# Buffer starts at multiples of 512 bytes, and another order for the last four quads of a split-product feed-forward kernel

### What is the reference?

```python
mod = (silu(c) @ wmod).reshape(8, 6, 1, 512)          # sa, ca, ga, sb, cb, gb
h = layernorm(x) * (1 + ca) + sa
xx = shift(h)                                          # the token before
k, v, r = (mix(h, xx, m) @ W.T for m, W in (...))      # 512 x 512 each
x = x + ga * ((sigmoid(r) * wkv(w, u, k, v)) @ Wo.T)
h = layernorm(x) * (1 + cb) + sb
y = gelu(h[:2048] @ w1) @ w2                           # 512 -> 4096 -> 512
x[:2048] += gb * (ew[:, 0] + ew[:, 1]) * y             # ga, gb kept away from zero
```

### Which lines change?

It does three things. Pads put the starts of the large buffers at multiples of 512 bytes, and small tensors are moved to make that fit. The last four quads go g14 p0, g15 p0, g14 p1, g15 p1, with buffers of their own for group 15 of the second weight matrix and for the gate. The scaling of half 0 follows from that one quad earlier, the early part of tiles 12 to 15 is done ahead of the last quad's product, and the adds of tiles 0 to 11 go one tile to a DMA.

```diff
+        def line_start(name):
+            base = -(-nc.sbuf_base // 32) * 32
+            pad = -base % 512
+            if pad:
+                sb(name, [P, pad // 4])
+            return base + pad
-        yT_at = nc.sbuf_base
+        yT_at = line_start("yT_pad")
...
-        bn6 = sb("bn6", [P, TT_, 6])
...
-        state_at = nc.sbuf_base
+        state_at = line_start("state_pad")
...
-        xin_at = nc.sbuf_base
+        per["siluT"] = sb("siluT", [P, CT, B])
+        bn6 = sb("bn6", [P, TT_, 6])
...
+        xin_at = line_start("xin_pad")
         xin = sb("xin", [P, 2, TT_, C])
-        hT_at = nc.sbuf_base
+        hT_at = line_start("hT_pad")
         hT = sb("hT", [P, CT, ST + 1])
-        mix_at = -(-nc.sbuf_base // 32) * 32
+        mix_at = line_start("mix_pad")
...
+        w2_lo_second = sb("w2_lo_second", [P, C], F32R)
         y_first = sb("y_first", [P, TT_, C])
...
+        w2_last_hi = at("w2_last_hi", [P, FT, C], w_at + 36 * KB, F32R)
+        w2_last_lo = at("w2_last_lo", [P, FT, C], w_at + 40 * KB, F32R)
+        f_gate = at("ffn_gate", [P, PAIRS, C], w_at + 44 * KB)
-        f_gate = w2raw
...
-            sp.wait_ge(w2lo_ready, GROUPS * 2)
+            sp.wait_ge(p4_in_psum, QUADS - 2)
             (the two gate loads)
-            sp.wait_ge(p4_in_psum, QUADS - 1)
             sp.dma_start(x1[:], rows[:, LATE:TOKT]).then_inc(x1_loaded, 16)
...
-            for n in range(0, LATE, 2):
-                pool.wait_ge(scaled_ready, n + 2)
-                pool.dma_start(rows[:, n:n + 2], (...two tiles...), accum_op=ALU.add).then_inc(out_added, 16)
+            for n in range(LATE):
+                pool.wait_ge(scaled_ready, n + 1)
+                pool.dma_start(rows[:, n], y[n], accum_op=ALU.add).then_inc(out_added, 16)
...
             (ScalarE, turn)
-                    if j % 2 == 1:
-                        w2_leading(it * 2 + j // 2)
+                    if j == 1 or j == 3 and not last:
+                        w2_leading(it * 2 + j // 2, w2_hi)
+                    if last and j == 2:
+                        act.wait_ge(p4_in_psum, QUADS - 2)
+                        w2_leading(GROUPS - 1, w2_last_hi)
...
             (TensorE, turn)
-                    n, p = it * 4 + j, j % 2
-                    q, g = j // 2, it * 2 + j // 2
+                    n, h = it * 4 + j, j % 2
+                    q, p = (j % 2, j // 2) if last else (j // 2, j % 2)
+                    g = it * 2 + q
...
             (VectorE, turn and after it)
-                    end = last and j == 3
+                    end = last and j == 2
+                    p, since = 1 - q, n - 3
+                    if last and j:
+                        p, since = j // 3, (None, n - 3, n - 2, n - 4)[j]
...
+                        if last and j == 3:
+                            early_finish(t - 4)
+                            early_residual(t - 4)
             over_turns(dve, turn)
             for t in range(TT_):
-                early_finish(t)
-                accumulate(QUADS - 1, 1, t, True)
+                accumulate(QUADS - 1, 1, t, True, QUADS - 2)
                 scale(QUADS - 1, 1, t)
-                early_residual(t)
```

More of the change, by code:

```diff
@@ L90, in network @@
         e1, ha = state_bufs[:, 0], state_bufs[:, 1]
-        xin_at = nc.sbuf_base
+        per["siluT"] = sb("siluT", [P, CT, B])
+        bn6 = sb("bn6", [P, TT_, 6])
+        mv = sb("mv", [P, TT_, 2])
+        lnv = sb("lnv", [P, TT_])
+        rstd = sb("rstd", [P, TT_])
+        nmr = sb("nmr", [P, TT_])
+        mod = sb("mod", [P, 2, CT])
+        xin_at = line_start("xin_pad")
         xin = sb("xin", [P, 2, TT_, C])
-        hT_at = nc.sbuf_base
+        hT_at = line_start("hT_pad")
         hT = sb("hT", [P, CT, ST + 1])
-        mix_at = -(-nc.sbuf_base // 32) * 32
+        f_bn6 = sb("ffn_bn6", [P, TOKT, 6])
+        f_lnv = sb("ffn_lnv", [P, TOKT])
+        mix_at = line_start("mix_pad")
         mix_hi = sb("mix_hi", [P, SPLIT, CT, ST], F32R)
@@ L103, in network @@
         per["wT_lo"] = sb("wT_lo", [P, SPLIT, CT, C], F32R)
+        w2_lo_second = sb("w2_lo_second", [P, C], F32R)
         y_first = sb("y_first", [P, TT_, C])
-        f_bn6 = sb("ffn_bn6", [P, TOKT, 6])
         f_mv = sb("ffn_mv", [P, TOKT, 2])
-        f_lnv = sb("ffn_lnv", [P, TOKT])
         f_rstd = sb("ffn_rstd", [P, TOKT])
@@ L111, in network @@
         wsum = sb("wsum", [P, TOKT])
-        w2_lo_second = sb("w2_lo_second", [P, C], F32R)
         B11, B21, T2, T3, B22, T1, N4 = range(7)
@@ L489, in _ @@
                 pool.wait_ge(out_stored[half], (step + 2) * 16)
-            for n in range(0, LATE, 2):
-                pool.wait_ge(scaled_ready, n + 2)
-                pool.dma_start(rows[:, n:n + 2], (y_first[:, n:n + 2] if n < TT_ else y_rest[:, n - TT_:n - TT_ + 2]), accum_op=ALU.add).then_inc(out_added, 16)
-            pool.wait_ge(out_added, LATE // 2 * 16)
+            for n in range(LATE):
+                pool.wait_ge(scaled_ready, n + 1)
+                pool.dma_start(rows[:, n], y[n], accum_op=ALU.add).then_inc(out_added, 16)
+            pool.wait_ge(out_added, LATE * 16)
         @block.scalar
@@ L550, in w1_leading, with w2_leading @@
                     nc.scalar.activation(w1q_hi[q][:, a - 1:z - 1], w1q[q][:, a:z], ACT.Copy).then_inc(w1hi_ready, 1)
-            def w2_leading(g):
+            def w2_leading(g, dest):
                 act.wait_ge(w2_loaded, g * 16 + 16)
                 for f in range(FT):
-                    nc.scalar.activation(w2_hi[:, f], w2raw[:, f], ACT.Copy).then_inc(w2hi_ready, 1)
+                    nc.scalar.activation(dest[:, f], w2raw[:, f], ACT.Copy).then_inc(w2hi_ready, 1)
             def take_p1(n, q, old):
@@ L771, in _ @@
             gelu(0, 0, 1)
-            w2_leading(0)
+            w2_leading(0, w2_hi)
             gelu(0, 0, 2)
@@ L858, in first_p34, with second_product @@
                 product(2, A22, N4, p, q).then_inc(p4_in_psum, 1)
-            def second_product(n, g, q, ts, old):
+            def second_product(n, g, q, ts, old, last_group=False):
+                whi, wlo = w2_hi, (w2_lo[0][:], w2_lo[1][:])
+                if last_group:
+                    whi, wlo = w2_last_hi, (w2_last_lo[:, 0], w2_last_lo[:, 1])
                 pe.wait_ge(hlo_ready, n * 4 + 4)
@@ L872, in second_product @@
                         hi, lo = hq_hi[q][:, f, l, tok], hq_lo[q][:, f, l, tok]
-                        nc.tensor.matmul(down[t % 4], hi, w2_hi[:, f], start=(f == 0), stop=False)
-                        nc.tensor.matmul(down[t % 4], hi, w2_lo[f][:], start=False, stop=False)
-                        last = nc.tensor.matmul(down[t % 4], lo, w2_hi[:, f], start=False, stop=(f == FT - 1))
+                        nc.tensor.matmul(down[t % 4], hi, whi[:, f], start=(f == 0), stop=False)
+                        nc.tensor.matmul(down[t % 4], hi, wlo[f], start=False, stop=False)
+                        last = nc.tensor.matmul(down[t % 4], lo, whi[:, f], start=False, stop=(f == FT - 1))
                     last.then_inc(y_in_psum, 1)
@@ L1094, in turn @@
                 for j in range(4):
-                    n, p = it * 4 + j, j % 2
-                    q, g = j // 2, it * 2 + j // 2
+                    n, h = it * 4 + j, j % 2
+                    q, p = (j % 2, j // 2) if last else (j // 2, j % 2)
+                    g = it * 2 + q
                     before = n - 1
-                    gb = it * 2 + (j - 1) // 2
+                    gb = it * 2 + (j == 2 if last and j else (j - 1) // 2)
                     old, new_x = not (first and j == 0), first and j < 2
@@ L1105, in turn @@
                     first_p7(n, p, q, old, new_x)
-                    second_product(before, gb, 1 - p, range(0, 4), True)
+                    second_product(before, gb, 1 - h, range(0, 4), True, last and j == 2)
                     first_p2(n, p, q, new_x)
                     first_p34(n, p, q, new_x)
-                    second_product(before, gb, 1 - p, range(4, 8), True)
+                    second_product(before, gb, 1 - h, range(4, 8), True, last and j == 2)
             over_turns(pe, turn)
-            second_product(QUADS - 1, GROUPS - 1, 1, range(8), True)
+            second_product(QUADS - 1, GROUPS - 1, 1, range(8), True, True)
         @block.vector
@@ L1130, in w1_rest, with w2_rest @@
                                             ALU.subtract).then_inc(w1lo_ready, 1)
-            def w2_rest(g):
+            def w2_rest(g, hi, lo):
                 if isinstance(g, int) and g == 0:
@@ L1136, in w2_rest @@
                     dve.wait_ge(w2hi_ready, g * 2 + f + 1)
-                    nc.vector.tensor_tensor(w2_lo[f][:], w2raw[:, f], w2_hi[:, f], ALU.subtract
+                    nc.vector.tensor_tensor(lo[f], w2raw[:, f], hi[:, f], ALU.subtract
                                             ).then_inc(w2lo_ready, 1)
@@ L1214, in h_rest, with accumulate @@
                                         ).then_inc(hlo_ready, 1)
```

(19 more changed lines are left out.)

### What did one profiled run look like?

How to read it: one execution, slowest core, us unless ns; L and a number is a source line. 1 busy time by engine, 2 the same in 40 slices (tenths; PEclk the granted TensorE clock), 3 DMA queues, 4 the chain that set the end, 5 groups by cost and what they waited for, 6 DMA issues and landing times.

```text
span 1585.3 us, 18642 instructions
## 1 busy us (share of the span) xinstructions
PE 1511.7 (95%) x6189; PEld 1131.0 (71%) x6189; DVE 1320.8 (83%) x1821; ACT 940.0 (59%) x1285; POOL 87.5 (6%) x82
## 2 busy tenths in 40 slices
PE   5799999999999999999998799999999999999995
PEld 3666776667766677666775578888888888888884
DVE  3799999999999999999978877767676677776767
ACT  4788888888888888888857633332332333333230
POOL 0000011100111001100011000000000000000001
PEclk9899999999999999999999899999999999999998
DMA  8013453333533335332645200000000000000016
GB/s 292 28 32 82 92 113 93 55 86 91 112 93 55 88 89 112 93 60 58 193 100 120 40 14 27 28 26 26 26 26 27 26 26 26 26 22 18 27 35 112
DMA packets 60341, 106.98 MB, mean 67 GB/s; under 512 B 4965, under 2 KB 21369, under 8 KB 60049
## 3 DMA queue, kind: packets, MB, share of 16 engines
q0 software_dynamic: 19072, 36.70, 15.2%
q1 hardware_dynamic: 41232, 69.81, 12.6%
HBM read 68.72 MB, written 37.78 MB: 67 GB/s over the span
## 4 chain that ended last, share of the span: by engine, by line
PE 44%; DVE 29%; ACT 14%; issue 11%; DMA 2%; DVEq 1%; SPq 0%; POOL 0%; ACTq 0%; POOLq 0%
PE proj L806 6%; PE proj L808 6%; PE proj L807 6%; DVE state L1328 5%; DVE whole L1301 5%; PE misc L875 3%; PE proj L873 3%; PE proj L875 3%; PE misc L873 3%; PE proj L874 3%; PE misc L874 3%; ACT whole L624 2%; ACT state_bufs L651 2%; DVE kp_er L1332 2%; DVE out_weight L1363 2%
## 5 line engine op out<-in xcount | busy, mean ns | idle before, releaser
L928 PE MATMUL proj<-mix_hi,wT_hi 128*128 128x512 f32 x768 | 316.2, 412 | 3.8 <-DVE mix_lo L1308 3.8
L930 PE MATMUL proj<-mix_hi,wT_lo 128*128 128x512 f32 x768 | 302.0, 393 | 0.0
L929 PE MATMUL proj<-mix_lo,wT_hi 128*128 128x512 f32 x768 | 301.0, 392 | 0.0
L571 ACT ACTIVATE hq<-hq 128x512 f32<-128x512 f32 x128 | 80.6, 630 | 295.1 <-DVE hq L1199 156.0
L951 PE MATMUL misc<-wT,yT 128*128 128x512 f32 x512 | 225.2, 593 | 3.4 <-DVE xres L1382 3.4
L806 PE MATMUL proj<-xq_hi,w1q_hi 128*128 128x512 f32 x448 | 177.7, 397 | 3.2 <-DVE xq_lo L1178 1.6
L951 PEld LDWEIGHTS misc<-wT,yT 128*128 128x128 f32 x512 | 96.8, 190 | 114.5 <-issue 112.1
L808 PE MATMUL proj<-xq_hi,w1q_lo 128*128 128x512 f32 x448 | 176.9, 395 | 0.0
L928 PEld LDWEIGHTS proj<-mix_hi,wT_hi 128*128 128x128 f32 x768 | 145.7, 190 | 40.5 <-DVE mix_lo L1308 7.9
L929 PEld LDWEIGHTS proj<-mix_lo,wT_hi 128*128 128x128 f32 x768 | 145.7, 190 | 35.3 <-issue 6.3
L930 PEld LDWEIGHTS proj<-mix_hi,wT_lo 128*128 128x128 f32 x768 | 145.2, 189 | 31.7
(11 more groups left out here) (167 smaller groups left out, 2654.0 us busy)
## 6 DMA issues: line engine op xcount, KB each, us to landing
xin<-in_x SPq DMA_DIRECT2D x16, 1024.0 KB, 5.3
num<-state POOLq DMA_DIRECT2D x32, 512.0 KB, 5.2
out<-xres POOLq DMA_DIRECT2D x30, 512.0 KB, 5.6
w1q<-in_w SPq DMA_DIRECT2D x32, 256.0 KB, 3.0
w2raw<-in_w SPq DMA_DIRECT2D x16, 512.0 KB, 3.3
y_rest<-out SPq DMA_DIRECT2D x3, 1024.0 KB, 5.6
whole<-in_wmod SPq DMA_DIRECT2D x1, 2048.0 KB, 14.4
gate<-gates SPq DMA_DIRECT2D x8, 256.0 KB, 4.1
```

The costliest lines, as they stand in the source:

```text
L928: nc.tensor.matmul(proj[m][:, i], hi, mix_hi[:, m, c], start=(c == 0), stop=False)
L929: nc.tensor.matmul(proj[m][:, i], hi, mix_lo[:, m, c], start=False, stop=False)
L930: last = nc.tensor.matmul(proj[m][:, i], lo, mix_hi[:, m, c], start=False, stop=(c == CT - 1))
```

### What were the times without the change?

| | us |
|---|---|
| time, median of 3 runs | 1589.38 |
| the profiled execution's own time | 1587.09 |
| its span | 1585.3 |
| TensorE busy (PE) | 1511.7 (95%) |
| VectorE busy (DVE) | 1320.8 (83%) |
| ScalarE busy (ACT) | 940.0 (59%) |
| GpSimd busy (POOL) | 87.5 (6%) |
| DMA traffic | 106.98 MB |

### What was expected?

TensorE was taken to bound 920 to 1540 us, then VectorE and the output adds the end. From 1589.4 us, 12.8 for the tail and 4 for the addresses came off, giving 1572.6; predicted 1572.5 us, range 1550 to 1579.

### Faster or slower?

New time over old: 0.9845, so faster.

The changed kernel takes 1564.39 us (median of 4 runs, 1562.69 to 1564.84) where the kernel before, run beside it, took 1588.74 us (1586.51 to 1589.48): a ratio of 0.9845, 95% interval 0.9832 to 0.9858, or 24.4 us less. The range of the prediction, 1550 to 1579, holds it; the predicted 1572.5 us is 8.1 us too long.

What follows compares the result with a forecast made beforehand.

Steps and rivals of the forecast that it cites:

- What bounds the part: Feed-forward part, 920 to 1540 us: TensorE sets the time, busy 618.29 of 620 us, one matmul each 233 ns.
- The term for the addresses: Matmuls of 512 columns: misplaced operands may cause lost time; 1.5 ns a matmul, 4 us, was taken as gain.
- The bound of that term: Feed-forward matmuls: if misplaced operands cause the 20 ns lost over 213 ns, up to 57 us could come back.
- The mixer gains little: Projections before 900 us: paced mostly by VectorE, so they gain little; no size given.
- The tail: End of kernel: half 0 and the early part done under running matmuls, stores by 1572.5 instead of 1585.3, gain 12.8 us.
- The strongest way to the other side: New addresses make weight loads and moving reads collide more, 6 ns a matmul or 17 us, giving 1594 us; slower: 0.04.

### Why the direction was right and two terms were mis-sized

The main cause of the measured gain is the pitch of TensorE's matmuls (start to start) in the feed-forward part: 226.7 ns instead of 232.3, which is 14.6 us from the first quad's copy out of PSUM to the last. It fell because the new buffer starts give the moving operand and the weights of neighbouring matmuls the same offset within 512 bytes. The second cause is the shorter tail, 9.3 us from the last quad's copy to the end. With the new buffer starts alone the kernel took 1574.51 us, 14.9 us less than before. The new order and tail alone gave 1578.94 us, 10.4 us less.

- **What bounds the part.** The prediction read that TensorE sets the time from 920 to 1540 us. That held: its pitch fell by 2.4% and the quads followed, from 20.91 to 20.40 us.
- **The term for the addresses.** This step failed in size. The prediction took 1.5 ns a matmul, 4 us, since "no row ties the loss to an address, and operands with different starts show nearly the same pitch". It was 5.7 ns. The comparison was within the feed-forward part, where unlike offsets were nearly everywhere: in the first product of three of the four quads of a turn, and in five of six matmuls of every second product. The contrast was in the same trace all the same. In the third quad of a turn both operands of the first product start at 480 bytes past a multiple of 512, except the rest part of the activations in two of the seven block products, and 24 of its matmuls take 5.52 us (1178.64 to 1184.16, 230 ns each), where in the next quad, with 384 and 480, they take 5.62 (1199.48 to 1205.10, 234 each). One stage earlier it was plainer. In the mixer before the change, 24 split matmuls in a row take 5.44 us, 226.7 ns each, at the same shape and the same granted clock (1.00, which is 2.4 GHz):

```profile
521.95 0.39 PE L928 MATMUL proj<-mix_hi,wT_hi 128*128 128x512 f32 x1
...
527.39 0.39 PE L928 MATMUL proj<-mix_hi,wT_hi 128*128 128x512 f32 x1
```

- **What the mixer's buffers had in common.** Added up from the kernel's list of buffers, all four of its split operands (`mix_hi`, `mix_lo`, `wT_hi`, `wT_lo`) started at 480 bytes past a multiple of 512. The feed-forward operands started at 128, 384, 448 and 480, and `w2_lo_second` at 352. The faster pitch was there before the change, for operands that agreed on an offset that is not a multiple of 512. With every large buffer 32 bytes past a multiple of 512 the kernel took 1564.02 us, the same as the changed kernel. So the pads work by making the offsets equal.
- **The bound of that term.** The prediction put it at 20 ns and 57 us, down to the 213 ns of 512 columns. Only 5.7 of the 20 ns came back: 226.7 ns was the shortest pitch that any kernel here held. The Trainium skill, "TensorE: Matmul & The Clock Gate", section "Back-to-back issue gap", gives N/2.4 + 2.5 ns as the isolated gap of one warm matmul, 216 ns at 512 columns. An estimate from that figure leaves another 31 us open (32 x 90 matmuls at 10.7 ns); no run here shows it.
- **The mixer gains little.** Right in the size: the first quad's copy came at 870.9 us before and 872.3 after. That VectorE paces the mixer is not shown, as from 200 to 500 us VectorE is busy 294.4 us and TensorE 296.1. The new starts had nothing to give its split products, as their operands agreed already.
- **The tail.** The prediction had 12.8 us for the new order and the new end. The traces have 9.3 (49.6 to 40.3 from the last quad's copy to the end), the run with them alone 10.4. TensorE did as forecast: its four waits of 0.24 to 0.99 us in the last product shrank to one of 0.29. What failed is the step that the early part of the last four tiles (their scaling and the sum with the loaded rows, eight operations) would be hidden under running matmuls. It put VectorE behind TensorE, and VectorE ended 4.6 us after the last matmul instead of 1.5. Without the eight operations the stretch fell by a further 3.8 us, and VectorE ended 1.7 us after the last matmul. The stores also took about 5 us to the end where 3.8 had been taken.
- **The strongest way to the other side.** The prediction held that the new addresses could make weight loads and moving reads collide more. They did the reverse, but that where the two lie to each other sets the pitch is what the runs bear out. With the first product's moving operand for half of the tokens 32 bytes past a multiple of 512 and `w1` of every second group 32 bytes short of one, the changed kernel took 1568.62 us in one run, 4.2 more. That the loss is a collision of the two reads is argued and not shown.

The predicted 16.8 us and the measured 24.4 thus differ by +10.6 to +10.9 us for the addresses and -2.4 to -3.5 for the tail. The two errors are of opposite sign, so the forecast time came nearer than its larger error, and that part is luck.

### What carries over to other kernels?

Where TensorE is the limit, get its pitch from the trace (here by an instruction that comes once a quad) and compare stages of the same shape and clock: 233 ns in one stage beside 227 in another is a loss with a cause, and operand addresses are a candidate. In a kernel that loads new weights for every matmul, as this split product does (fp32r, 128x128 weights, 512 columns), give the moving operand and the weights the same offset within 512 bytes. Work that is moved ahead of the last product is only free while the engine that does it keeps pace with TensorE.

### What did the runs show of the hardware?

- The pitch of TensorE's matmuls goes by how the moving operand lies to the weights that are loaded beside it. In two runs the changed kernel had the moving operand of the first product for the second half of the tokens some bytes past a multiple of 512, and `w1` of every even group as many bytes short of one, first 64 and then 32. The table has the first 24 matmuls of a first product, with the distance as the start of the moving operand less that of the weights, within 512 bytes:

| distance, bytes | kernel | 24 matmuls, us | pitch, ns |
|---|---|---|---|
| 0 | changed | 5.44 | 227 |
| +64 | 64-byte run, one shifted | 5.50, 5.51 | 229, 230 |
| +64 | 32-byte run, both shifted | 5.50 | 229 |
| +128 | 64-byte run, both shifted | 5.57 | 232 |
| +32 | 32-byte run, one shifted | 5.60, 5.60 | 233, 233 |
| -64 | before | 5.60 | 233 |
| -96 | before | 5.62 | 234 |

- The loss does not grow with the distance: 32 bytes cost more than 128, and 128 more than 64. The two rows of the kernel before also stand behind second products that were slow themselves, so that the sign matters is not shown. A distance of 128 costs, so equal offsets within 128 bytes are not enough; 256 was not tried, and neither was what in the memory or the array causes the loss.
- The Trainium skill, "TensorE: Matmul & The Clock Gate", section "Step-by-step: what each phase is for", says that TensorE has two independent SBUF read ports and that loading the next weights steals no read bandwidth from the running matmul. The runs here don't bear that out for unlike offsets: where they are equal the pitch is 226.7 ns, but with `w1` alone 64 bytes short, or the moving operand alone 64 past, the distances between starts mostly repeat 226, 229 and 232 ns over each three matmuls of the first product. So the load and the running matmul are not free of each other there.
- The loss lasts beyond its cause. In the run with 64 bytes the second product reads only buffers that agree. Behind a first product with the moving operand shifted, its first eleven matmuls still take 2.55 us (232 ns each), and the next twelve 2.72 us (227 ns each), as the next rows of TensorE's timeline show (the quad with both operands shifted); behind one with only `w1` shifted it runs at 227 ns from the start. This comes twice in a quad, some 0.1 us in all, and accounts for it that the quad with only the moving operand shifted lost 0.21 us and the one with only `w1` shifted 0.11, at nearly the same pitch of their first products. A mismatch is not the only thing that starts it: in the mixer before, with operands that agree, the eleven matmuls behind a row of short transposes take 2.53 us (519.42 to 521.95, 230 ns each) before the pitch of 227 ns is there.

```profile
1161.92 0.40 PE L888 MATMUL proj<-w_hi,hq_hi 128*128 128x512 f32 x1
...
1164.47 0.39 PE L890 MATMUL proj<-w_hi,hq_lo 128*128 128x512 f32 x1
...
1167.19 0.39 PE L890 MATMUL misc<-w_hi,hq_lo 128*128 128x512 f32 x1
```
